# A third attention with plain products in batch 0 and split products, queries too, from batch 1 on

### What is the reference?

```python
def _L1_xattn_ref(inputs_q, inputs_k, inputs_v, Wq, bq, Wk, bk, Wv, bv, Wo, bo):
    q = jnp.einsum('bsf,fhd->bshd', inputs_q, Wq) + bq
    k = jnp.einsum('bsf,fhd->bshd', inputs_k, Wk) + bk
    v = jnp.einsum('bsf,fhd->bshd', inputs_v, Wv) + bv
    q = q / jnp.sqrt(jnp.asarray(q.shape[-1], q.dtype))
    attn = jax.nn.softmax(jnp.einsum('bqhd,bkhd->bhqk', q, k), axis=-1)
    x = jnp.einsum('bhqk,bkhd->bqhd', attn, v)
    return jnp.einsum('bqhd,hdo->bqo', x, Wo) + bo

x = x + _L0_xattn_ref(_layernorm(x), ctx_1024, ctx_1024, ...)
x = x + _L0_ffn_ref(_layernorm(x), ...)       # an attention, then 8 experts, two for each token
x = x + _L1_xattn_ref(_layernorm(x), ctx_1024, ctx_1024, ...)
x = x + _L1_ffn_ref(_layernorm(x), ...)       # 16 experts, six for each token
```

### What was edited?

In batch 0 the projections of keys and values and the scores become plain products, and the splits that fed them go, those of the first weights and context during the mixture's last tiles too. From batch 1 on the projection of queries is made of parts too: ScalarE and GpSimd split its weights and, once for each batch, the normalised tokens. While the slot table is made, TensorE gets eight products of the identity matrix, 128 x 512, whose results nobody reads. Some tiles get other places in SBUF.

```diff
 def _weight_splits(m):
 
-    uses = [("wk", m + 2)] * (m + 2 < NC1) + [("wv", m // VG + 1)] * (m % VG == 1 and m // VG + 1 < NC1 // VG)
-    return uses + [("ct", m // HP + 1)] * (m % HP == 2 and m // HP + 1 < B)
-
-
-LOWS = [("ct", 0), ("wk", 0), ("wk", 1), ("wv", 0), ("k", 0), ("k", 1), ("q", 0, 0), ("q", 0, 1)]
+    uses = [("wk", m + 2), ("wq", m + 2)] * (HP <= m + 2 < NC1)
+    uses += [("wv", m // VG + 1)] * (m % VG == 1 and HP // VG <= m // VG + 1 < NC1 // VG)
+    uses += [("ct", m // HP + 1)] * (m % HP == VG and m // HP + 1 < B)
+    return uses + [("nt", m // HP + 1)] * (m % HP == HP - 2 and m // HP + 1 < B)
+
+
+LOWS = []
 for _m in range(NC1):
-    LOWS += [("k", _m + 1)] * (0 < _m < NC1 - 1) + [("q", _m + 1)] * (_m < NC1 - 1) + _weight_splits(_m)
+    LOWS += [("k", _m + 1), ("q", _m + 1)] * (HP <= _m + 1 < NC1) + _weight_splits(_m)
...
-        WQ = [place(f"WQ{i}", [P, DK, P], F32, rR1 + 4 * KB + KB * i) for i in range(2)]
-        WV = halves("WV", [P, DK, VG * P], rR1 + 6 * KB, 4 * KB)
+        WQ = [halves(f"WQ{i}", [P, DK, P], rR1 + 4 * KB + 2 * KB * i, KB) for i in range(2)]
+        WV = halves("WV", [P, DK, VG * P], rR1 + 8 * KB, 4 * KB)
+        NTH = [place("NTH0", [P, S], F32R, rmask), place("NTH1", [P, S], F32R, rdump)]
+        NTL = place("NTL", [P, DK, T], F32R, rR1 + 32 * KB)
...
             def weights_low(use):
                 kind, i = use
                 pool.wait_ge(c_wh, WH_AT[use] + 1)
-                low_part(WK[i % 2] if kind == "wk" else WV if kind == "wv" else CT[i % 2])
+                if kind == "nt":
+                    for k in range(DK):
+                        t = slice(i * S, i * S + S)
+                        last = nc.gpsimd.tensor_tensor(NTL[:, k, t], NT[:, k, t], NTH[k][:].bitcast(F32), ALU.subtract)
+                    last.then_inc(c_low, 1)
+                else:
+                    low_part(WK[i % 2] if kind == "wk" else WQ[i % 2] if kind == "wq" else WV if kind == "wv" else CT[i % 2])
 
...
-            for use in (("ct", 0), ("wk", 0), ("wk", 1), ("wv", 0)):
-                weights_low(use)
-            keys_low(0)
             pool.wait_ge(s_e["idx"], 2)
             for s in range(2):
                 pool.wait_ge(s_yst[s], 16 * ((NT0 + 1 - s) // 2))
             for tb in range(RT):
                 gather(tb)
-            keys_low(1)
-            for x in range(2):
-                first_queries_low(x)
             pool.wait_ge(ld["rows1"], 32)
             for m in range(NC1):
                 if m in (0, 1, 3):
                     pool.wait_ge(c_nat, max(2, RT * m + 1))
                     for r in range(RT):
                         gather(RT * ((m + 1) // 2 + 1) + r)
-                if m + 1 < NC1:
-                    if m:
-                        keys_low(m + 1)
+                if HP <= m + 1 < NC1:
+                    keys_low(m + 1)
                     queries_low(m + 1)
...
+            def keep_busy(count):
+
+                for _ in range(count):
+                    mm(PS[6], idf[:], idf[:].unsqueeze(1).to_broadcast([P, RT, P]), start=True, stop=True)
+
+            keep_busy(3)
             for g in range(TOP0 * TB):
                 i, tb = divmod(g, TB)
+                if g == TB:
+                    keep_busy(1)
                 pe.wait_ge(s_pick, g + 1)
...
+            keep_busy(4)
             pe.wait_ge(s_e["te"], 1)
             pe.wait_ge(ld["ew"], 32 * E0)
...
             def keys_c(m):
                 b, p = divmod(m, HP)
-                pe.wait_ge(c_low, max(LOW_AT["wk", m], LOW_AT["ct", b]) + 1)
-                project_parts(bank1(("k", m)), lambda h, k: WK[m % 2][h][:, k, :], lambda h, k: CT[b % 2][h][:, k, :])\
-                    .then_inc(c_gw, 1)
+                bank = bank1(("k", m))
+                if b == 0:
+                    pe.wait_ge(ld["wkq1" if m % 2 else "wkq0"], 32 * (m // 2 + 1))
+                    if m == 0:
+                        pe.wait_ge(ld["ctx1_0"], 16)
+                    last = project(bank, lambda k: WK[m % 2][2][:, k, :], lambda k: CT[0][2][:, k, :], S)
+                else:
+                    pe.wait_ge(c_low, max(LOW_AT["wk", m], LOW_AT["ct", b]) + 1)
+                    last = project_parts(bank, lambda h, k: WK[m % 2][h][:, k, :], lambda h, k: CT[b % 2][h][:, k, :])
+                last.then_inc(c_gw, 1)
 
             def first_queries_c(x):
                 t = slice(2 * P * x, 2 * P * (x + 1))
-                project(bank1(("q", 0, x)), lambda k: WQ[0][:, k, :], lambda k: NT[:, k, t], 2 * P).then_inc(c_gw, 1)
+                project(bank1(("q", 0, x)), lambda k: WQ[0][2][:, k, :], lambda k: NT[:, k, t], 2 * P).then_inc(c_gw, 1)
 
             def queries_c(m):
                 b, p = divmod(m, HP)
-                project(bank1(("q", m)), lambda k: WQ[m % 2][:, k, :], lambda k: NT[:, k, b * S:b * S + S], S)\
-                    .then_inc(c_gw, 1)
+                bank, t = bank1(("q", m)), slice(b * S, b * S + S)
+                if b == 0:
+                    last = project(bank, lambda k: WQ[m % 2][2][:, k, :], lambda k: NT[:, k, t], S)
+                else:
+                    pe.wait_ge(c_low, max(LOW_AT["wq", m], LOW_AT["nt", b]) + 1)
+                    last = project_parts(bank, lambda h, k: WQ[m % 2][h][:, k, :], lambda h, k: NTL[:, k, t] if h else NTH[k][:])
+                last.then_inc(c_gw, 1)
 
             def values_to_bank(i, bank=None):
                 g, c = divmod(i, RT)
                 b, p = divmod(g * VG, HP)
-                pe.wait_ge(c_low, max(LOW_AT["wv", g], LOW_AT["ct", b]) + 1)
-                project_parts(bank1(("v", i)) if bank is None else bank, lambda h, k: CT[b % 2][h][:, k, c * P:c * P + P],
-                              lambda h, k: WV[h][:, k, :]).then_inc(c_gw, 1)
+                if bank is None:
+                    bank = bank1(("v", i))
+                if b == 0:
+                    pe.wait_ge(ld["wv1"], 16 * (g + 1))
+                    last = project(bank, lambda k: CT[0][2][:, k, c * P:c * P + P], lambda k: WV[2][:, k, :], VG * P)
+                else:
+                    pe.wait_ge(c_low, max(LOW_AT["wv", g], LOW_AT["ct", b]) + 1)
+                    last = project_parts(bank, lambda h, k: CT[b % 2][h][:, k, c * P:c * P + P], lambda h, k: WV[h][:, k, :])
+                last.then_inc(c_gw, 1)
 
...
             def scores_c(s):
                 m, r = divmod(s, RT)
                 if m == 0 and r % 2 == 0:
-                    pe.wait_ge(c_low, LOW_AT["q", 0, r // 2] + 1)
+                    pe.wait_ge(c_gr, G_AT["q", 0, r // 2] + 1)
+                elif r == 0 and m < HP:
+                    pe.wait_ge(c_gr, G_AT["q", m] + 1)
                 elif r == 0:
                     pe.wait_ge(c_low, LOW_AT["q", m] + 1)
                 if s >= 2:
                     pe.wait_ge(c_ex, s - 1)
-                terms = [(QH, KH), (QL, KH), (QH, KL)]
+                terms = [(Q1, K1)] if m < HP else [(QH, KH), (QL, KH), (QH, KL)]
                 for n, (q, k) in enumerate(terms):
...
+            def query_weights_high(m):
+                act.wait_ge(ld["wkq1" if m % 2 else "wkq0"], 32 * (m // 2 + 1))
+                af(WQ[m % 2][0][:], WQ[m % 2][2][:], ACT.Copy).then_inc(c_wh, 1)
+
+            def rows_high(b):
+                act.wait_ge(c_gw, G_AT["q", HP * b - 1] + 1)
+                act.wait_ge(c_gr, G_AT["m", 2 * b + 1] + 1)
+                for k in range(DK):
+                    last = af(NTH[k][:], NT[:, k, b * S:b * S + S], ACT.Copy)
+                last.then_inc(c_wh, 1)
+
...
-            context_high(0)
-            key_weights_high(0)
             moe0_tile(NT0 - 2, 1)
-            key_weights_high(1)
-            value_weights_high(0)
...
-                dve.wait_ge(c_gr, G_AT["q", 0, x] + 1)
-                t = slice(2 * P * x, 2 * P * (x + 1))
-                v.tensor_scalar(QH[0][:, t], Q1[0][:, t], 1.0, None, ALU.mult).then_inc(c_rh, 1)
 
...
-                    if r == 0 and m + 1 < NC1:
-                        if m:
-                            keys_high(m + 1)
+                    if r == 0 and HP <= m + 1 < NC1:
+                        keys_high(m + 1)
                         queries_high(m + 1)
```

More of the change, by code:

```diff
@@ L261, in build @@
         OS = [place(f"OS{i}", [P, S], F32, rR1 + 10 * KB + 2 * KB * i) for i in range(2)]
-        maskw = place("maskw", [P, S], F32)
+        rmask, rdump = region(2 * KB), region(2 * KB)
+        maskw = place("maskw", [P, S], F32, rmask)
         PTf = [[place(f"PTf{i}_{c}", [P, HQ, S - c * P], F32, rPT + 20 * KB * i + KB * c * (9 - c)) for c in range(RT)]
                for i in range(2)]
-        dump = [place("dump0", [P, S], F32), place("dump1", [P, S], F32, rnrm + 2 * KB)]
+        dump = [place("dump0", [P, S], F32, rdump), place("dump1", [P, S], F32, rnrm + 2 * KB)]
         nrmh = [place(f"nrmh{i}", [P, D], F32, o) for i, o in
@@ L601, in key_query_weights @@
```

(18 more changed lines are left out.)

### Where does the old version spend its time?

The page is one execution under the profiler, slowest core; times in us unless marked ns, Lnnn a source line. Parts: engine busy times, 40 slices in busy tenths (PEclk is TensorE's granted clock), DMA queues, the critical chain, the costliest instruction groups (busy, mean ns, idle before and its releaser), DMA issues.

```text
span 1836.2 us, 32439 instructions
## 1 busy us (share of the span) xinstructions
PE 1640.9 (89%) x11184; PEld 1111.1 (61%) x11185; DVE 1096.3 (60%) x2964; ACT 888.0 (48%) x2066; POOL 365.1 (20%) x403
## 2 busy tenths in 40 slices
PE   4898989978888886999999688999999999998998
PEld 1555555533333385999998354566566566567887
DVE  3676767755556364222223788866776676767776
ACT  2787878635555412334334365665655655630000
POOL 0111111103441121111113542232222121110000
PEclk9999999889999876999999798999999999999999
DMA  7687778400000191111112310100110010020001
GB/s 270 231 288 262 264 254 278 140 1 1 1 1 1 41 379 41 38 34 37 37 34 83 98 35 24 52 24 24 29 29 17 20 30 15 15 80 1 1 0 46
DMA packets 74720, 149.62 MB, mean 81 GB/s; under 512 B 7040, under 2 KB 49920, under 8 KB 70112
## 3 DMA queue, kind: packets, MB, share of 16 engines
q1 hardware_dynamic: 71184, 138.65, 22.4%
q0 software_dynamic: 3408, 9.31, 1.8%
HBM read 96.68 MB, written 51.25 MB: 81 GB/s over the span
## 4 chain that ended last, share of the span: by engine, by line
PE 74%; DVE 10%; ACT 8%; issue 4%; DMA 1%; POOL 1%; SPq 0%; DVEq 0%; ACTq 0%; POOLq 0%
PE PS L1331 9%; PE PS L793 9%; PE PS L1195 8%; PE PS L1180 7%; PE PS L1286 5%; PE PS L1301 5%; PE PS L1228 4%; PE PS L999 4%; PE PS L860 4%; PE PS L1276 3%; PE PS L882 3%; PE PS L1260 3%; PE PS L893 2%; PE PS L1019 2%; ACT PTf L1613 1%
## 5 line engine op out<-in xcount | busy, mean ns | idle before, releaser
L1729 ACT ACTIVATE P<-PS,nm 128x512 f32<-128x512 f32 x256 | 174.3, 693 | 198.9 <-DVE nm L2306 198.8
L2003 DVE CUSTOM_DVE_ANT_0 dump<-PS,maskw 128x256 f32<-128x256 f32 (+3 forms) x256 | 114.8, 487 | 92.1 <-PE PS L1004 86.9
L1914 DVE CUSTOM_DVE_ANT_0 SN<-PS,SR 128x128 f32<-128x128 f32 (+3 forms) x256 | 115.2, 487 | 87.8 <-PE PS L864 87.5
L1286 PEld LDWEIGHTS PS<-idf,P 128*128 128x128 f32 x1024 | 116.8, 143 | 78.6 <-issue 50.2
L1286 PE MATMUL PS<-idf,P 128*128 128x128 f32 x1024 | 139.6, 281 | 24.9 <-ACT PTb L1738 24.7
L2306 DVE TENSOR_REDUCE nm<-PS 128x2 f32<-128x1024 f32 x128 | 150.4, 1214 | 17.3 <-PE PS L1276 17.1
L1195 PEld LDWEIGHTS PS<-xT,W1c 128*128 128x128 f32 x1248 | 148.3, 195 | 4.3 <-ACT xT L1666 2.4
L1195 PE MATMUL PS<-xT,W1c 128*128 128x128 f32 x1248 | 148.8, 279 | 1.8 <-ACT xT L1666 1.8
L1180 PE MATMUL PS<-EW,hT 128*128 x624 | 141.4, 380 | 0.0
L999 PE MATMUL PS<-QP,KP 32*128 32x128 f32 (+3 forms) x512 | 107.7, 494 | 36.7 <-ACT PTf L1613 33.4
L1613 ACT ACTIVATE PTf<-PS 128x512 f32<-128x512 f32 (+3 forms) x256 | 97.9, 435 | 82.9 <-PE PS L999 82.7
(11 more groups left out here) (311 smaller groups left out, 3339.9 us busy)
## 6 DMA issues: line engine op xcount, KB each, us to landing
SR<-rel SPq DMA_DIRECT2D x16, 1024.0 KB, 7.5
rel<-EN SPq DMA_DIRECT2D x15, 1024.0 KB, 4.8
SR<-rel SPq DMA_DIRECT2D x16, 768.0 KB, 5.8
rel<-EN SPq DMA_DIRECT2D x15, 768.0 KB, 4.1
SR<-rel SPq DMA_DIRECT2D x16, 512.0 KB, 4.4
EW<-in_fc1T SPq DMA_DIRECT2D x8, 1024.0 KB, 12.6
EW<-in_fc2T SPq DMA_DIRECT2D x8, 1024.0 KB, 12.7
rel<-EN SPq DMA_DIRECT2D x15, 512.0 KB, 3.2
```

The source lines that it names most:

```text
L1286: last = nc.tensor.transpose(TR1[j][:, c * P:c * P + P], P1[s % 4][:, j, c * P:c * P + P], idf[:])
L1729: last = af(P1[s % 4][:, j, :], PD[s % 2][:, j, :], ACT.Exp, bias=nm1[:, s % 4, j:j + 1], accum_out=sm1[:, s % 4, j:j + 1])
```

### What were the times without the change?

| | |
|---|---|
| time, median of 3 | 1841.11 us (1834.17 to 1845.56) |
| the profiled execution: time, span, granted clock | 1838.15 us, 1836.2 us, 0.958 |
| busy, share of the span: TensorE, VectorE, ScalarE, GpSimd | 89%, 60%, 48%, 20% |
| chain that ended last: TensorE, VectorE, ScalarE | 74%, 10%, 8% |

### What happened to the run time?

Change in run time: -1.6%.

The kernel after takes 1811.62 us (median of 4; 1809.29 to 1813.16), against 1841.15 us before: a ratio of 0.9842, 95% interval 0.9809 to 0.9875, or 29.5 us less. The profiled execution took 1810.38 us, with a span of 1808.2 us and a mean granted clock of 0.966.

The account below looks back on a forecast made before the run. TensorE was taken to bound batches 1 to 3, and batch 0 together with VectorE. The sum 1841 - 12 - 3 - 2.5 gave about 1823, set to 1822 us for possible hidden overlap, range 1805 to 1840.

Parts of the forecast that it names:

- where the forecast had 3: Batch 0: keys, values, scores, VectorE's copies, the start's split and TensorE's clock together give about -3 us.
- 6 us for VectorE's copies that go: Batch 0, VectorE: it loses some 15 copies of 0.43 us each, -6 us.
- plain scores between -15 and +15 us: Batch 0, TensorE, 32 tiles: 1.9 us each if heads take turns, 0.9 together, against at most 1.4 in parts; put at 0.
- the plain projections of keys and values: Batch 0, TensorE: 16 projections turned from parts to plain at +0.5 us each, +8 us.
- as was forecast in kind: Batch 0: a busier TensorE should keep more than 0.93 of its granted clock.
- +8, 0, -6 and -1: Batch 0: keys and values +8 us, scores 0, VectorE's copies -6, one split fewer at the start about -1.
- 24 query projections at -0.5 us: Batches 1 to 3, TensorE: queries in parts take 1.38 us instead of 1.88, for 24 head pairs -12 us.
- The added splits: Batches 1 to 3: new copies and subtractions go to ScalarE and GpSimd, which have slack a whole pair ahead.
- Forecast -2.5 us: Slot table: identity products fill idle TensorE and win most of the first expert tile's 3.2 us unless they overrun.

### Why was the prediction right in direction and range, and wrong in its terms?

The change took the kernel from 1841.15 to 1811.62 us; forecast were 1822 us, 1805 to 1840. The largest part of the outcome, 13.1 of the 28.0 us between the profiled spans, came from batch 0, where the forecast had 3. The largest single cause that the runs show there is this: GpSimd no longer subtracts low parts of keys and queries while VectorE adds the gathered expert rows; by that overlap the maxima of the scores came late, and with them ScalarE's exponentials and TensorE's next products. With the overlap taken away from the kernel before, all products left as they were, batch 0 from its second pair of heads on (the stretch, in what follows) fell from 138.8 to 132.2 us; with such subtractions put beside the adds of the kernel after, it rose from 125.7 to 131.9. The changed places in SBUF are not the cause: the adds took 481 ns with the places of before, once GpSimd waited for them, and 927 ns with those of after.

- **Batch 0, VectorE: the step that failed.** The prediction counted 6 us for VectorE's copies that go. VectorE lost 17.0 us in the stretch, 11.9 of them from 24 adds that shrank from 976 to 481 ns without being touched by the change. The row with 976 ns stood in the profile, beside adds of the same size elsewhere in the kernel at 479 ns (those of the second mixture, which read one operand from PSUM); that double price was the hint, and it was passed over. The copies did free some 6 us of VectorE, 14 of 0.43 us in the stretch, but are worth little: with 13 of them made again in the kernel after (12 in the stretch) it grew by 1.8 us. With GpSimd filling memory in place of subtracting, the adds stayed at 481 ns and the kernel at 1810.3 us, so the cause is GpSimd's reading, not its being busy. The Trainium skill, "SBUF — State Buffer", section "Who interferes with whom", says that an instruction of VectorE with two SBUF inputs contends with one of GpSimd that reads SBUF, and not with one that only writes it; by that rule the fills had to leave the adds alone and the subtractions not, and the traces agree (481 and 927 ns).
- **Batch 0, TensorE.** The prediction put plain scores between -15 and +15 us, hung on whether two heads work in the array together. They do: a tile of plain scores takes 1.0 us, where two heads in turn would need 1.9. Against the parts in place that is 0.1 to 0.2 us more for a tile (two tiles take 1.92 us, in parts 1.59 where TensorE was not held up), some 5 us over 32 tiles where the forecast put 0; and the plain projections of keys and values cost some 0.3 us each (1.81 to 1.82 us from their start to that of the next product, against 1.49 to 1.50), 5 us over 16 where it put 8. The gain of batch 0 is thus not one of fewer product records. The granted clock of the stretch rose from 0.91 to 0.98, as was forecast in kind, and TensorE was busy as long as before (119.1 and 118.2 us). The forecast gave this rise no number: its terms for batch 0, +8, 0, -6 and -1, add up to +1, and the 4 us from there to its -3 can only be the clock's.
- **What is left of batch 0.** Of 13.0 us the overlap explains 6 to 7 and the copies at most some 2. The other 4 to 5 us came with the plain products, their higher clock and the shorter way from projection to scores; no run separates these, and it stays open. What the trace does show is where the 13.0 us lie: TensorE stood for 19.6 us of the stretch before and 7.5 after, and its wait for the copies of the transposed weights fell from 17.8 to 5.5.
- **Batches 1 to 3: right mechanism, term too large.** 24 query projections at -0.5 us made -12 us; the stage lost 7.1, and all of it came back (7.3 us) when the queries alone were made plain again. The 0.5 us came of two different measures: the plain projection at its whole busy time, 1.88 us, and the parts at 0.23 us a record, 1.38 us, from the second mixture's row of hundreds. By one measure for both the difference is 0.2 to 0.3 us: 1.72 and 1.40 us as pieces of the chain, 1.81 and 1.56 to 1.59 us from the start to that of the next product, 1.88 and 1.64 to 1.66 us from the first record's start to the last one's end. For 24 that is between 5 and 8 us. The added splits cost no time that shows, as forecast.
- **Slot table: right, and in part by chance.** Forecast -2.5 us, measured -3.1 from the first one-hot table to the loading of the first expert's activation. The first expert tile fell from 6.77 us at a granted clock of 0.54 to 3.84 us at 1.00. Before, TensorE had stood for 5.9 us until the tokens came; after, the identity products kept it busy until 0.6 us before. In traces of the kernel before with small edits elsewhere the first tile took 5.18 to 6.39 us, so a part of the 3.1 us is the chance of when the clock rises.
- The two misses had opposite signs, 10 us too little in batch 0 and 5 too much in batches 1 to 3. The remaining 4.7 us (-1.7 ahead of the slot table, -1.0 in the mixture, -2.0 at the end) lie mostly where the code is the same. So it is partly luck that 1822 us came within some 10 us of the time: it was missed on both sides, and a part of the rest was no work of the change.

### What carries over to other kernels?

When an instruction of VectorE takes twice what the same shape takes elsewhere, look in the timeline at what GpSimd does at that moment before counting it as work: a change that takes an instruction from GpSimd may pay on VectorE. Order such pairs: here a wait of GpSimd for VectorE's adds won 0.4% (ratio 0.9962) without any change of what is computed. A second wait, ahead of weights that TensorE was about to need, made TensorE stand 8.6 us for them instead of 3.6, though the two times (ratios 0.9967 and 0.9962) cannot be told apart. Take the price of a short series of products from a series as short, in the place where it will stand, not from a long one, and both sides of a difference by the same measure.

### What did the runs show of the hardware that was not expected?

- Two adds of 128x256 with both tensors in SBUF took 1.00 us alone and 2.93 us beside two GpSimd subtractions of 1.4 us each. The maximum of the scores, which reads PSUM, kept its 1.21 us in both kernels. But two operands in SBUF are not needed for a delay: a normalisation of 128x256, which reads one tensor of SBUF, took 2.38 us in the kernel after beside a subtraction of 128x1024, and 1.30 us beside a fill that reads nothing, against 0.40 to 0.41 us alone.
- Products over 64 rows, two heads in the two halves of the array, overlap in float32: 1.0 us for two of 512 columns, which one after the other would need 4 x 0.47 = 1.9 us.
- The six float32r products of a split projection (128x128 by 512 columns) take 1.49 to 1.59 us in place and the two float32 products that they replace 1.81: the split wins an eighth to a sixth.
